# Moving work around the outside of a tuned loop: output-phase sums, row write-backs, loop entry, opening and tail

## What was changed

- Output phase, row write-backs: `pe_back` 0 to 5 stand before groups 20, 23, 44, 47, 50, 53 (before: 19, 21, 43, 45, 50, 52); `dve_back` 0 to 3 before groups 23, 26, 46, 49 (before: 23, 24, 47, 48), and `dve_back(5)` after group 55's tokens.
- The four combinations of the last pair are made by VectorE before groups 9 to 12 and no longer by GpSimd in the last pair.
- `act_o_tokens(7)` stands before the last `act_attended`.
- The loops of ScalarE and VectorE end one pair earlier and that pair is written out; the first weight and tokens of the output projection stand between it and the last pair. The load of the second weight piece is issued earlier.
- Loop entry: VectorE makes `c22` of k before two other steps (the count that waits on it is adapted by `swapped`); in the first pair, ScalarE and VectorE make `snap1` and `c11` of q ahead of the exponentials and the maximum.
- Opening: the third tile's `pool_rstd` stands before the last chunk of `downT_lo`, which then waits for that tile's normalisation, and VectorE normalises it before the gated low parts.
- Tail: the last tile's first four transposes stand inside the down product of the tile before.

```diff
@@ pe_ffn_down
                 last = mm3(dst[:, :], hT_hi[:, i, :], hT_lo[:, i, :],
                            d_hi[:, i, :], d_lo[:, i, :], i == 0, i == NR - 1)
+                if transposes and i == NR - 2:
+                    pe_ffn_gated_transpose(pe, n + 1, 0)
@@ pe_m3
-            pe.wait_ge(s[f"{g}_sum"], 3 * p + 3)
+            pe.wait_ge(s[f"{g}_sum"], 2 if swapped(g, p) else 3 * p + 3)
@@ act_pair
-                if final and j == 0:
-                    act_o_weight(act, 0)
-                    act_o_tokens(act, 0)
                 act_prob_transposed(act, u, j)
+                if first and j == 0:
+                    act_snap1(act, "q", p + 1)
+                    act_c11(act, "q", p + 1)
...
+                if final and j == 3:
+                    act_o_tokens(act, 7)
                 act_attended(act, p, j)
@@ act_output
-            for m in range(7, OGROUPS):
+            for m in range(8, OGROUPS):
@@ dve_pair
-                if final and j == 0:
-                    dve_o_weight(dve, 0)
-                    dve_o_tokens(dve, 0)
                 dve_prob_transposed(dve, u, j)
                 if first and j == 0:
+                    dve_c11(dve, "q", p + 1)
                     dve_softmax_max(dve, 1, 1)
-                if not final:
+                elif not final:
@@ dve_output
+        def dve_att_sum(dve, n):
+            op, name, a, b, alu, after = ((T3, "comb_t3", B22, B12, ALU.subtract, None),
+                                          (T1, "comb_t1", B12, B11, ALU.subtract, None),
+                                          (T2, "comb_t2", T3, B11, ALU.add, "comb_t3"),
+                                          (N4, "comb_n4", B21, T2, ALU.subtract, "comb_t2"))[n]
+            dve.wait_ge(s["av_copied"], 4 * PAIRS)
+            dve.wait_ge(s[f"kept_o{op}"], 16 * LAST)
+            if after:
+                dve.wait_ge(s[after], PAIRS)
+            nc.vector.tensor_tensor(att_tile(op), att_tile(a), att_tile(b), alu).then_inc(s[name], 1)
...
             for m in range(7, OGROUPS):
+                if m in (9, 10, 11, 12):
+                    dve_att_sum(dve, m - 9)
...
-                elif m in (23, 24, 47, 48):
-                    dve_back(dve, {23: 0, 24: 1, 47: 2, 48: 3}[m])
+                elif m in (23, 26, 46, 49):
+                    dve_back(dve, {23: 0, 26: 1, 46: 2, 49: 3}[m])
@@ pool_pair
+            if final:
+                return
             pool_t3(pool, p)
@@ load_pair
+            if last == 2:
+                load_wo_first(sp_, 1)
@@ gpsimd, opening
             for c in range(DC):
+                if c == DC - 1:
+                    pool_rstd(pool, 2, 0)
+                    pool.wait_ge(s["xn_ready"], 3)
                 pool.wait_ge(s["down_hi"], c + 1)
@@ tensor
-                if m in (19, 21, 43, 45, 50, 52):
-                    pe_back(pe, {19: 0, 21: 1, 43: 2, 45: 3, 50: 4, 52: 5}[m])
+                if m in (20, 23, 44, 47, 50, 53):
+                    pe_back(pe, {20: 0, 23: 1, 44: 2, 47: 3, 50: 4, 53: 5}[m])
...
-            pe_ffn_down(pe, 2 * NT - 2, again=True)
-            pe_ffn_gated_transpose(pe, 2 * NT - 1)
+            pe_ffn_down(pe, 2 * NT - 2, again=True, transposes=True)
+            pe_ffn_gated_transpose(pe, 2 * NT - 1, 1)
@@ scalar (vector alike)
-            with act.Fori(1, PAIRS - 1) as p:
+            with act.Fori(1, PAIRS - 2) as p:
                 act_pair(act, p)
+            act_pair(act, PAIRS - 2)
+            act_o_weight(act, 0)
+            act_o_tokens(act, 0)
             act_pair(act, LAST, final=True)
@@ vector, opening
+                if second:
+                    dve_normalise(dve, n + 1, 0, at(t + 1))
@@ vector, loop entry
+            dve_c22(dve, "k", 0)
             dve_low(dve, "q", 0, 3, acc["q"][:, :])
             dve_c21_sum(dve, "k", 0)
-            dve_c22(dve, "k", 0)
```

More of the change, by code:

```diff
@@ L320, in pe_ffn_up_second, with pe_ffn_gated_transpose @@
             last.then_inc(s["up_ready"], 1)
-        def pe_ffn_gated_transpose(pe, n):
-            for i in range(NR):
+        def pe_ffn_gated_transpose(pe, n, half=None):
+            for i in range(NR) if half is None else range(4 * half, 4 * half + 4):
                 c = next(c for c, (a, b) in enumerate(CHUNKS) if EXPERTS + (i + 1) * P <= b)
-                if i == 0 or c != before:
+                if i % 4 == 0 or c != before:
                     pe.wait_ge(s["hg_ready"], 3 * n + c + 1)
@@ L333, in pe_ffn_gated_transpose, with pe_ffn_down @@
                     last.then_inc(s["hT_ready"], 1)
-        def pe_ffn_down(pe, n, dst=fb, first=False, last_tile=False, again=False):
+        def pe_ffn_down(pe, n, dst=fb, first=False, last_tile=False, again=False, transposes=False):
             d_hi, d_lo = (downT2_hi, downT2_lo) if again else (downT_hi, downT_lo)
@@ L363, in product, with swapped @@
             return mm
+        def swapped(g, p):
+            return g == "k" and isinstance(p, int) and p == 0
         def pe_m1(pe, g, p):
@@ L676, in act_snap2 @@
             elif not isinstance(p, int) or p > 0:
-                act.wait_ge(s["k_sum"], 3 * p - 1)
+                act.wait_ge(s["k_sum"], 3 if swapped("k", p - 1) else 3 * p - 1)
             act_copy(s2[:, :], acc[g][:, :]).then_inc(s[f"{g}_snap"], 1)
@@ L690, in act_c21 @@
         def act_c21(act, g, p):
-            act.wait_ge(s[f"{g}_sum"], 3 * p + 2)
+            act.wait_ge(s[f"{g}_sum"], 3 if swapped(g, p) else 3 * p + 2)
             act_rounded(g, 1, yz[:, :])
         def act_c22(act, g, p):
-            act.wait_ge(s[f"{g}_sum"], 3 * p + 3)
+            act.wait_ge(s[f"{g}_sum"], 2 if swapped(g, p) else 3 * p + 3)
             act_rounded(g, 2, s7[g][:, :])
@@ L826, in act_pair @@
                     act_exp(act, u + 1, j + 1, 1)
-                if final:
+                if first and j == 0:
+                    pass
+                elif final:
                     if j == 0:
@@ L1158, in dve_pair @@
                         dve_o_weight(dve, j + 1)
-                elif j == 0:
+                elif j == 0 and not first:
                     dve_low(dve, "q", p + 1, 0, yz[:, :])
@@ L1245, in dve_output @@
                     dve_normalise(dve, NT, 0, xt2(0))
-                    dve_back(dve, 5)
                 if m % 2 == 0:
@@ L1249, in dve_output @@
                 dve_o_tokens(dve, m)
+            dve_back(dve, 5)
             dve_ffn_transposed(dve, NT)
@@ L1415, in pool_pair @@
                 pool_w_operands(pool, "k", p + 2)
+            if final:
+                return
             pool_t3(pool, p)
-            if not (final or last_w):
+            if not last_w:
                 pool_w_split(pool, "q", p + 2, 0)
             pool_t1_t2(pool, p)
-            if final:
-                pool_n4(pool, p)
-                return
             pool_c22(pool, "q", p + 1)
@@ L1599, in _ @@
             load_pair(sync, PAIRS - 2, last=2)
-            load_wo_first(sync, 1)
             for m in range(1, 4):
@@ L1639, in _ @@
             pool.wait_ge(s["up_split"], KD + 1)
-            pool_rstd(pool, 2, 0)
             pool_rstd(pool, 0, 1)
@@ L1894, in _, with step @@
             dve_ffn_transposed(dve, 1, xT1_hi, xT1_lo)
-            def step(t, n, att=True, last=False, early=False, stats=True, half1=False, combined=None, opening=False,
+            def step(t, n, att=True, last=False, early=False, stats=True, half1=False, combined=None, opening=False, second=False,
                      src=ub, down=fb, at=xt):
@@ L1905, in step @@
                     dve_combined(dve, combined)
-                if not last and not opening:
+                if not (last or opening or second):
                     dve_normalise(dve, n + 1, 0, at(t + 1))
@@ L1924, in _ @@
             dve.wait_ge(s["xr_loaded"], 16)
-            step(1, 1, att=False, src=ub2, down=ub[0])
+            step(1, 1, att=False, second=True, src=ub2, down=ub[0])
             stats_after(0)
@@ L1971, in _ @@
             dve_pair(dve, 0, first=True)
-            with dve.Fori(1, PAIRS - 1) as p:
+            with dve.Fori(1, PAIRS - 2) as p:
                 dve_pair(dve, p)
+            dve_pair(dve, PAIRS - 2)
+            dve_o_weight(dve, 0)
+            dve_o_tokens(dve, 0)
             dve_pair(dve, LAST, final=True)
```

## What the kernel has to compute

```python
def _ffn(x, A, B, Wr):            # x is normalised
    scores = x @ Wr.T             # 64 experts of rank 16
    top_vals, top_idx = top_k(scores, 16)
    gates = softmax(top_vals)
    G = zeros.at[top_idx].set(gates)
    h = einsum('nd,krd->nkr', x, A)
    return einsum('nkr,kdr->nd', h * G[:, :, None], B) * 2.0

def _attn(x, wq, wkv, wo):        # 4 sequences of 256, 32 heads of 128, causal
    ...
    attn = einsum('bhqk,bkhd->bqhd', probs, v)
    return einsum('bse,ed->bsd', attn, wo)

x = x + 0.5 * _ffn(_layernorm(x))
x = x + _attn(_layernorm(x))
x = x + 0.5 * _ffn(_layernorm(x))
```

## Baseline

| | us |
|---|---|
| median of 3 runs | 1060.87 (1060.15 to 1063.87) |
| the profiled execution | 1061.25 |
| its span | 1059.5 |
| TensorE busy | 1034.3 (98%) |
| VectorE busy | 688.7 (65%) |
| ScalarE busy | 556.0 (52%) |
| GpSimd busy | 539.1 (51%) |
| chain that ended last | TensorE 90%, VectorE 5%, ScalarE, DMA, GpSimd and issue 1% each |

### Profiler output for the unedited kernel

How to read it: one execution, slowest core, us unless ns; L and a number is a source line. 1 busy time by engine, 2 the same in 40 slices (tenths; PEclk the granted TensorE clock), 3 DMA queues, 4 the chain that set the end, 5 groups by cost and what they waited for, 6 DMA issues and landing times.

```text
span 1059.5 us, 18769 instructions
## 1 busy us (share of the span) xinstructions
PE 1034.3 (98%) x5588; PEld 892.0 (84%) x5588; DVE 688.7 (65%) x1811; ACT 556.0 (52%) x1480; POOL 539.1 (51%) x476
## 2 busy tenths in 40 slices
PE   8999999999989999999999999999989999999997
PEld 7899788888778888888888888888877778789996
DVE  6778852433457766767667676677676988666553
ACT  4112455554357666667676676766666556441110
POOL 5331279996268777778777778877311000010000
PEclk9999999999999999999999999999999999999999
DMA  9700255772623443443443444434477868750000
GB/s 369 301 0 0 80 191 186 269 267 90 228 83 138 134 147 126 148 157 130 155 142 118 139 158 143 154 129 142 142 282 274 294 230 279 270 171 11 20 20 31
DMA packets 83704, 168.17 MB, mean 159 GB/s; under 512 B 8529, under 2 KB 24913, under 8 KB 82641
## 3 DMA queue, kind: packets, MB, share of 16 engines
q1 hardware_dynamic: 83664, 167.68, 45.6%
HBM read 102.37 MB, written 63.44 MB: 157 GB/s over the span
## 4 chain that ended last, share of the span: by engine, by line
PE 90%; DVE 5%; ACT 1%; DMA 1%; POOL 1%; issue 1%; SPq 0%; POOLq 0%; ACTq 0%; DVEq 0%
PE bank L274 27%; PE bank L276 26%; PE bank L275 26%; PE bank L534 4%; PE bank L552 3%; PE bank L523 3%; DVE o_lo L925 2%; PE bank L330 1%; POOL downT_lo L1636 1%; PE bank L282 1%; DVE ow_lo L925 1%; DMA wo_raw<-wo 1%; DMA o_raw<-keep_o 0%; PE bank L354 0%; ACT bank L646 0%
## 5 line engine op out<-in xcount | busy, mean ns | idle before, releaser
L1258 POOL TENSOR_SCALAR ve<-mv 128x1 f32<-128x1 f32 x24 | 6.4, 265 | 283.9 <-DVE mv L932 283.7
L646 ACT ACTIVATE bank<-bank,nmax 128x128 f32<-128x128 f32 (+1 forms) x256 | 105.9, 453 | 3.0 <-DVE nmax L1046 3.0
L1059 DVE TENSOR_SCALAR prob<-bank,rinv 128x128 f32<-128x128 f32 (+1 forms) x256 | 95.1, 413 | 4.5
L1046 DVE CUSTOM_DVE_ANT_0 bank<-bank,mask 128x128 f32<-128x128 f32 (+1 forms) x256 | 83.7, 389 | 19.5 <-PE bank L276 19.5
L274 PE MATMUL bank<-xc_lo,wq_hi 128*128 128x512 f32 x224 | 93.7, 418 | 2.3 <-DVE qT_lo L925 1.2
L274 PE MATMUL bank<-o_lo,ow_hi 128*128 128x512 f32 x224 | 89.5, 399 | 6.1 <-DVE o_lo L925 6.1
L925 DVE TENSOR_TENSOR o_lo<-o_raw,o_hi 128x1024 fp32r<-128x1024 f32 x56 | 69.7, 1246 | 32.8 <-ACT o_hi L600 32.6
L600 ACT CAST o_hi<-o_raw 128x1024 fp32r<-128x1024 f32 x56 | 59.0, 1056 | 58.1 <-DMA o_raw<-keep_o 49.5
L274 PE MATMUL bank<-xc_lo,wk_hi 128*128 128x512 f32 x224 | 87.7, 392 | 1.8 <-DVE s7k L1087 1.5
L276 PE MATMUL bank<-o_hi,ow_hi 128*128 128x512 f32 x224 | 88.1, 393 | 0.0
L276 PE MATMUL bank<-xc_hi,wq_hi 128*128 128x512 f32 x224 | 88.0, 393 | 0.0
(11 more groups left out here) (163 smaller groups left out, 3183.5 us busy)
## 6 DMA issues: line engine op xcount, KB each, us to landing
o_raw<-keep_o SPq DMA_DIRECT2D x49, 512.0 KB, 4.0
keep_v<-out_hl SPq DMA_DIRECT2D x64, 256.0 KB, 2.3
v<-keep_v SPq DMA_DIRECT2D x64, 256.0 KB, 3.5
keep_o<-att_comb SPq DMA_DIRECT2D x60, 256.0 KB, 3.0
keep_o<-att SPq DMA_DIRECT2D x45, 256.0 KB, 3.1
stage_v<-wv SPq DMA_DIRECT2D x4, 2048.0 KB, 9.0
stage_wq<-wqk SPq DMA_DIRECT2D x16, 512.0 KB, 3.3
keep_vraw<-out_raw SPq DMA_DIRECT2D x64, 128.0 KB, 2.1
```

The lines of the kernel that those rows point to most:

```text
L646: nc.scalar.activation(sp[b][:, a:e], sp[b][:, a:e], ACT.Exp, bias=nmax[:, c:c + 1], scale=-1.0, accum_out=rsum[:, c:c + 1]).then_inc(s["e ...
L1046: nc.vector.tensor_tensor_reduce(out=sp[b][:, a:e], in0=sp[b][:, a:e], in1=mask[:, a:e], scale=-SCALE, scalar=BIG, op0=ALU.add, op1=ALU.mi ...
L1059: nc.vector.tensor_scalar(prob[:, b, a:e], sp[b][:, a:e], rinv[:, c:c + 1], None, ALU.mult).then_inc(s["p_ready"], 1)
```

## Timing with the edit

New time over old: 0.9848, so faster.

| | before | after |
|---|---|---|
| median, us | 1061.05 (1060.15 to 1063.87, 4 runs) | 1045.15 (1044.07 to 1047.01, 4 runs) |
| ratio, 95% interval | | 0.9848 (0.9824 to 0.9872) |
| profiled execution, us | 1061.25 | 1047.01 |
| its span, us | 1059.5 | 1045.2 |
| mean granted clock of TensorE | 0.994 | 0.995 (0.995 to 0.998 over the four runs) |

The change saves 15.9 us, more than twice the 7 us forecast. The profiled execution of after is the slowest of its four and has the lowest granted clock (0.995; the others 0.997 and 0.998), so its trace shows only 14.3 us of it: 11.7 us less idle time, and 2.6 us less busy time for the same matmuls.

The account below looks back on a forecast made before the run. TensorE was taken to bound the kernel, idle only 25.2 of 1059.5 us. Terms 3.6 + 1.8 + 1.2 + 0.5 + 1.2 + 0.6 - 1.0 = 7.9, less about 0.9, gave 7 us from 1060.9: 1054.0 us, range 1050.0 to 1059.0.

Parts of the forecast that it names:

- Row write-backs, forecast 3.6 us: Output phase: TensorE's two waits for the rows added to x go whole, 3.6 us, with transposes back two groups later.
- Opening, forecast 1.2 us: Opening: of TensorE's 1.9 us wait for xn, the normalised third tile, 1.2 us should be gained.
- part of it may be the load of x: Opening: reason for counting only 1.2 of the 1.9 us wait for xn, the load perhaps causing some of it.
- Loop entry and first pair, forecast 1.7 us: Loop entry: the wait for s7k (1.5 us) should give 1.2, that for qT_lo (1.2 us) about 0.5.
- something comes back there: Loop entry: qT_lo's work moves before the exponentials and some waiting returns, so its 1.2 us wait gives about 0.5.
- Tokens of group 7, forecast 1.8 us: Output phase: group 7's tokens ahead of the last copy take some 1.8 of 2.4 us of o_lo waits.
- the sums, forecast minus 1.0: Output phase: four 512-column sums added to VectorE, charged 1 us for running late before a stretch where VectorE is full.
- Group 0, forecast to keep its wait of 3.7 us: Start of group 0: the longest o_lo wait, 3.7 us, stays, as weight and tokens still follow the whole pair before.
- Tail, forecast 0.6 us: Tail: of TensorE's 1.0 us wait for hT_lo, about 0.6 us should be gained.
- Less about 0.9 for waits that reappear: Whole kernel: about 0.9 us taken off the summed gain of 7.9 us for waits reappearing one step on.
- The strongest way to end slower: Sums (2.8 us) delay VectorE's full stretch whole, first pair's late exponentials cost 2 us, small waits only move; about 1062 us.

## Review

### Why the prediction was wrong

It forecast 1054.0 us (1050.0 to 1059.0), 7 us of gain; 1045.15 was measured, 15.9 us below the kernel before. That the gain would be single waits outside the loop over the pairs was right: the loop takes 463.3 us before and 463.0 after. **The step that failed is the price of the waits.** The forecast took each at its listed length or less, then took off 1.0 us for four sums added to VectorE and 0.9 for waits that reappear. **The main cause of the outcome is that TensorE's waits at four places outside the loop went nearly whole, 10.4 us as listed, and that they cost more than listed: mostly some 0.25 us more each, and one of them 1.7 us of slow matmuls behind it.** The four stretches together are 13.8 of the 14.3 us that the traces show.

Undoing one part alone brought its stretch back. With the write-backs of rows at their old places the kernel took 1052.66 us, with the old order at loop entry 1050.47, with the old opening 1049.8; these three are clear of the noise in the times too. With the tokens of group 7 made late again (1049.45) or the sums back on GpSimd (1047.97) the times alone do not settle it. But TensorE's stretch from the last pair's fourth transposes to the end of group 18 took 41.6 and 40.8 us there, against 39.5 to 39.8 in the five kernels with unchanged code in it. Point by point:

- **Row write-backs, forecast 3.6 us: right in mechanism, and in size by the traces before and after (4.0, two waits and what they cost beyond their length).** One count in the argument was off: the second transposes back stand level with the adding that they wait for (both before group 23) and the fourth one group behind it (47 and 46), not two. Before they stood two groups ahead (21 and 45, against 23 and 47), so the shift was enough. With the old places alone put back, 6.7 us by the trace and 7.5 by the medians came back, as one load took 5.60 us in place of 4.59 and eight matmuls ran at 1.2 GHz.
- **Opening, forecast 1.2 us: 3.3 by the traces, too small.** The step "part of it may be the load of x" failed: statistics of that tile were ready at 21.94 us, and GpSimd was in a 2.4 us subtraction until 24.34. The whole wait of 1.86 us went, and with it the nine slow matmuls behind it (0.43 us apart in place of 0.23, 1.7 us), which the forecast had left out. The granted clock of the stretch from 20 to 40 us went from 0.91 to 1.00. With the opening undone alone the wait, 0.91 and 3.2 us came back. The six kernels with the new opening reach the second product of q between 281.4 and 282.6 us, so the 3.3 is good to about 0.7.
- **Loop entry and first pair, forecast 1.7 us: 3.6.** The step "something comes back there", for which 1.0 of the two waits' 2.7 was held back, failed: nothing came back. A third wait of 0.15 us went too, and each of the three had cost 0.17 to 0.28 us beyond its listed length. With the order undone alone, the same 3.6 us came back.
- **Tokens of group 7, forecast 1.8 us, and the sums, forecast minus 1.0: 2.8 in the stretch where both act.** The charge for the sums had the wrong sign. In the stretch where they stand VectorE had waited for ScalarE, so 0.69 us each cost nothing, and leaving GpSimd they ended an overlap in which `o_lo` took 2.3 us in place of 1.2. Back on GpSimd they cost 1.35 us in this stretch; the tokens' order alone costs 2.1, as VectorE starts its busiest stretch later.
- **Group 0, forecast to keep its wait of 3.7 us: right.** The written-out pair moves nothing ahead of what it followed. In the profiled execution after, twelve slow matmuls stand behind the wait, against nine before, which is 1.0 us of lead lost; that is this execution's luck and not the change's doing, as the stretch takes 12.6 us before and 12.45 to 12.6 in all six kernels with a part undone, and 13.6 there alone.
- **Tail, forecast 0.6 us: none, wrong in mechanism.** The transposes did move up, but VectorE's order has the sum of the tile before ahead of both pieces of the last `hT_lo`, and that sum waits for the whole down product. The wait is 1.0 us in both, and with the tail undone as well.
- **"Less about 0.9 for waits that reappear": one of 0.32 us did.**
- **In no term of the forecast: 1.2 us behind the last matmul.** The last store of the output took 3.2 us from issue to landing in the trace before and 2.0 in the other seven.
- **The strongest way to end slower** needed the sums to push VectorE's full stretch back whole. It did not happen: from 800 to 850 us VectorE is busy 23.28 and 22.59 of 25 us where it was 16.99 and 25.00, and the one wait of TensorE there is 0.32 us.

The timeline of the tail after, on which the point on the tail rests (start, us, engine line op, idle before and its releaser; L1039 is the sum of the tile before):

```profile
1034.45 0.60 PE L330 MATMUL bank<-ident,hg 128*128 128x128 f32 x4
1034.65 0.75 DVE L1039 SCALAR_TENSOR_TENSOR x<-bank,ginv,x 128x512 f32<-128x512 f32 x1 [5.44 <-PE bank L276]
1035.09 0.58 ACT L606 CAST hT_hi<-bank 128x512 fp32r<-128x512 f32 x1 [0.55 <-PE bank L330]
1035.32 1.28 DVE L935 TENSOR_TENSOR hT_lo<-bank,hT_hi 128x512 fp32r<-128x512 f32 x2
...
1036.05 0.50 PE L274 MATMUL bank<-downT_lo,hT_hi 128*128 128x512 f32 x1 [1.00 <-DVE hT_lo L935]
```

What stays open: whether the kernel before always has the slow last store, as there is one profile of it; the tail's change does not make the difference, since the kernel with the tail undone has a store of 2.0 us too. How often the clock falls behind a wait was not tried, and the medians cannot split the small parts, as each ratio is uncertain by about 0.2%. That the parts add up is shown by the traces and not by the times: the medians of the six kernels with a part undone stand 4.65, 7.5, 2.8, 5.3, 4.3 and 2.1 us above the changed kernel, 26.7 in all, and still 23.4 by the ratios, against 15.9 saved. Only 2.6 us of that excess are seen in a trace: with the rows' old places alone put back, the stretch from group 19 on takes 107.5 us, and in the kernel before 104.9. Nor does any run show whether the written-out pair, the earlier load and the tail bring a small gain: with the three undone the kernel took 1047.23 us, and no stretch of its trace is longer by more than 0.3 us.

### What to carry to other kernels

On an engine that is 98% busy, a wait is worth its length plus what stands around it: measure from start to start of the matmuls on both sides of it, and add what those behind it lose at the lower clock. Put a transfer back or a small operation where its consumer's position in one engine's list lies level with its producer's in the other's or behind it, counted in groups of work; a consumer ahead of it waits for loads it does not need. Compare the same stretch in every trace that has the same code there, before a difference of two single traces is put down to the change. Before charging a new operation to an engine, see whether that engine waits there for another one, and what the operation was disturbing where it came from.

### What the runs showed of the hardware

- TensorE fell to 1.2 GHz behind waits as short as 1.86 and 1.92 us (some nine matmuls of 512 columns, 1.7 us lost), but not each time. Of the first wait for added rows, 1.93 us in the kernel before had clock 1.00 behind it, and 1.92 us at the same place with only the old places put back had eight slow matmuls. The second such wait of that run, 2.7 us, had none. The wait of 3.7 us ahead of group 0 had matmuls at 1.2 GHz behind it in all eight traces, six to twelve.
- The fall does not always come right behind the wait. Before, the first matmuls behind the 3.7 us ran 0.23 us apart and those 0.43 us apart began 1.3 us after the first (timeline of the kernel before):

```profile
776.93 0.40 PE L276 MATMUL bank<-o_hi,ow_hi 128*128 128x512 f32 x1
777.16 0.40 PE L274 MATMUL bank<-o_lo,ow_hi 128*128 128x512 f32 x1
777.40 0.54 PE L275 MATMUL bank<-o_hi,ow_lo 128*128 128x512 f32 x1
777.74 0.63 PE L276 MATMUL bank<-o_hi,ow_hi 128*128 128x512 f32 x1
778.16 0.63 PE L274 MATMUL bank<-o_lo,ow_hi 128*128 128x512 f32 x1
```

- A GpSimd sum and a VectorE subtraction that started while it ran, both reading SBUF, took 2.39 and 2.32 us in place of 1.30 and 1.22. The VectorE subtraction that had started together with the GpSimd sum kept its 1.22.
- A wait of TensorE among matmuls of 512 columns cost up to 0.28 us more, from start to start, than the view of waits lists (1.44 us for 1.17; 0.16 to 0.28 more for the others).
